# Later steps for the routing work of half batches inside the attention of an adaLN block with a mixture of experts

**Profile.** One profiled execution on the slowest core, in us unless ns is written; L12 is line 12 of the kernel. 1 busy time (PEld: TensorE's weight loads), 2 busy tenths in 40 slices (PEclk: granted clock), 3 DMA queues, 4 the chain that ended last, 5 costly groups with the idle time before them and its releaser, 6 DMA issues. The chain is left out here.

```text
span 1125.7 us, 20490 instructions
## 1 busy us (share of the span) xinstructions
PE 986.2 (88%) x5994; PEld 569.8 (51%) x5995; DVE 780.4 (69%) x2460; ACT 570.7 (51%) x938; POOL 436.4 (39%) x568
## 2 busy tenths in 40 slices
PE   4898999998999999999999877318999999999995
PEld 2454433333333333333332323317888888888884
DVE  3657688886898889988889854665555555555552
ACT  1454466664766667666576794434333333333331
POOL 1332232222225334253342445433555555555553
PEclk9999999998999999999999988558999999999998
DMA  4396295444257453664534407432444444444443
GB/s 152 123 231 159 95 156 89 68 65 110 38 112 142 61 131 73 112 142 64 136 65 151 178 27 250 198 111 52 80 80 79 83 80 82 80 81 80 81 78 51
DMA packets 85692, 118.96 MB, mean 106 GB/s; under 512 B 16017, under 2 KB 60566, under 8 KB 83958
## 3 DMA queue, kind: packets, MB, share of 16 engines
q1 hardware_dynamic: 68918, 91.03, 35.0%
q0 software_dynamic: 16704, 27.08, 13.6%
HBM read 77.02 MB, written 39.53 MB: 104 GB/s over the span
## 5 line engine op out<-in xcount | busy, mean ns | idle before, releaser
L808 ACT ACTIVATE att_prob<-att_ps 128x384 f32<-128x384 f32 (+2 forms) x384 | 303.0, 812 | 169.5 <-PE att_ps L729 166.9
L609 PE MATMUL att_ps<-att_ks,att_qs 96*128 96x512 bf16 (+3 forms) x768 | 247.3, 334 | 31.8 <-DVE att_negmax L1126 17.9
L1124 DVE CUSTOM_DVE_ANT_0 att_masked<-att_ps,mask 128x128 bf16<-128x128 f32 (+3 forms) x512 | 236.2, 482 | 17.2 <-PE att_ps L609 16.3
L729 PE MATMUL att_ps<-att_qs,att_ks 98*128 98x512 bf16 (+3 forms) x768 | 238.9, 333 | 10.0 <-ACT att_prob L808 8.2
L1002 POOL TENSOR_SCALAR_AFFINE_SELECT att_prob<-att_prob 128x256 f32<-128x256 f32 x256 | 109.2, 427 | 333.7 <-ACT att_prob L808 332.3
L609 PEld LDWEIGHTS att_ps<-att_ks,att_qs 96*128 96x128 bf16 x768 | 75.1, 98 | 248.2 <-issue 65.7
L1126 DVE TENSOR_REDUCE att_negmax<-att_ps 128x1 f32<-128x512 f32 x256 | 175.5, 686 | 28.6 <-PE att_ps L609 24.2
L706 PE MATMUL att_ps<-att_prob,att_vs 128*32 128x512 f32 (+3 forms) x1536 | 168.5, 512 | 1.4 <-POOL att_prob L1002 1.1
L1736 POOL DMA_INDIRECT exp_gb<-batch_gates,exp_batch x71 | 70.0, 986 | 164.2 <-DVE exp_y L1753 90.7
L1727 POOL DMA_INDIRECT out<-exp_y,exp_token x71 | 112.6, 1586 | 28.9 <-issue 21.4
L1770 DVE TENSOR_TENSOR exp_h<-exp_h,exp_ps 128x512 f32<-128x512 f32 x71 | 48.9, 688 | 104.9 <-PE exp_ps L1649 104.9
(11 more groups left out here) (193 smaller groups left out, 1505.0 us busy)
## 6 DMA issues: line engine op xcount, KB each, us to landing
att_qs<-q_parts SPq DMA_DIRECT2D x96, 128.0 KB, 4.6
att_ks<-k_parts SPq DMA_DIRECT2D x96, 128.0 KB, 7.2
exp_x<-x_by_expert SPq DMA_DIRECT2D x71, 129.0 KB, 2.1
wu<-in_wu SPq DMA_DIRECT2D x8, 1024.0 KB, 7.5
q_parts<-prj_parts SPq DMA_DIRECT2D x16, 384.0 KB, 2.5
k_parts<-prj_parts SPq DMA_DIRECT2D x16, 384.0 KB, 2.6
prj_x<-in_x SPq DMA_DIRECT2D x8, 512.0 KB, 5.3
rte_x<-in_x SPq DMA_DIRECT2D x8, 512.0 KB, 5.0
```

The lines of the kernel that those rows point to most:

```text
L609: return nc.tensor.matmul(ps[:, bank, 0:n], qs[g][0:PRODUCTS * DH, head, qt * P:(qt + 1) * P], ks[g][0:PRODUCTS * DH, head, k0:k0 + n], st ...
L729: ins = nc.tensor.matmul(ps[:, bank, at:at + width], ks[g][0:ROWS, head, kt * P:(kt + 1) * P], qs[g][0:ROWS, head, q0:q0 + width], start=T ...
L808: nc.scalar.activation(prob[s % 2][:, head, 0:n], ps[:, ST + 2 * (c % 2):ST + 2 * (c % 2) + 2, :].rearrange("p a n -> p (a n)")[:, 0:n], A ...
L1124: return nc.vector.tensor_tensor_reduce(masked[v][:, 0:n], ps[:, bank, 0:n], keep["mask"][:, BLK - n:], -1.0, -MASKED, ALU.add, ALU.min, out)
```

**Starting point.**

| | before |
|---|---|
| median of 3 runs, us | 1128.76 (1126.45 to 1130.81) |
| profiled execution: its time / its span, us | 1127.69 / 1125.7 |
| TensorE busy | 986.2 us, 88% |
| VectorE busy | 780.4 us, 69% |
| ScalarE busy | 570.7 us, 51% |
| GpSimd busy | 436.4 us, 39% |
| mean granted TensorE clock | 0.953 |

**Reference program.**

```python
mod = (silu(c) @ wmod).reshape(B, 6, 1, D)          # B=4, S=1024, D=256
h = layernorm(x) * (1 + ca) + sa
x = x + ga * attention(h)                            # 16 heads of 16, causal, softmax, then @ wo.T
h = layernorm(x) * (1 + cb) + sb
xn = rms_norm(h, scale)
top2 = top_k(xn @ w_router.T, 2)                     # 8 experts
moe = sum over the two: weight * down_e(u * silu(gate)),  (u, gate) = split(xn @ w_up_e.T)
x = x + gb * (moe + h)
```

**Patch.** Steps of the half batches inside the attention move. The projection of both parts, and nearly all that follows it, is done one step later; the two transposes two steps later, with the second part of the squares (35 to 37) and the first left at 33; the reciprocals of the softmax sums of half batch 0 go from step 3 to step 6, those of the others stay. No instruction is added or removed, and the ring's order follows from the tables.

```diff
-OP_AT, XT_AT, SC_AT, RK_AT = (16, 18), (32, 34), 38, 42
+OP_AT, XT_AT, SC_AT, RK_AT = (17, 19), (34, 36), 39, 43
...
 # ScalarE
-                    if rel == 25 or rel == 26:
-                        take_z(h, rel - 25)
+                    if rel == 26 or rel == 27:
+                        take_z(h, rel - 26)
                     if rel == XT_AT[0] or rel == XT_AT[1]:
                         take_transposed(h, rel // XT_AT[1])
-                    if rel == 33 or rel == 35:
-                        take_squares(h, rel // 35)
+                    if rel == 33 or rel == 37:
+                        take_squares(h, rel // 37)
...
 # GpSimd
-                    if rel == 22:
+                    if rel == 23:
                         take_rstd(h)
-                    if rel == 42:
+                    if rel == 43:
                         take_rrms(h)
...
 # VectorE
-                    if rel == 3:
+                    if rel == (3 if h else 6):
                         take_recips(h, h + (h == INSIDE), H)
...
                     if rel == 14 or rel == 15:
                         divide(h, rel - 14)
                     if rel == OP_AT[0] or rel == OP_AT[1]:
                         add_x(h, rel // OP_AT[1])
-                    if rel == 19 or rel == 20:
-                        take_stats(h, rel - 19)
+                    if rel == 20 or rel == 21:
+                        take_stats(h, rel - 20)
...
-                    if rel == 28 or rel == 30:
-                        modulate(h, (rel - 28) // 2, 0)
                     if rel == 29 or rel == 31:
-                        modulate(h, (rel - 29) // 2, 1)
+                        modulate(h, (rel - 29) // 2, 0)
+                    if rel == 30 or rel == 32:
+                        modulate(h, (rel - 30) // 2, 1)
...
```

More of the change, by code:

```diff
@@ L924, in route_at @@
                 for h, rel in halves_at(i, c):
-                    if rel == 25 or rel == 26:
-                        take_z(h, rel - 25)
+                    if rel == 26 or rel == 27:
+                        take_z(h, rel - 26)
                     if rel == XT_AT[0] or rel == XT_AT[1]:
                         take_transposed(h, rel // XT_AT[1])
-                    if rel == 33 or rel == 35:
-                        take_squares(h, rel // 35)
-                    if rel == 44 or rel == 45:
-                        take_xn(h, rel - 44)
-                    if rel == 46:
+                    if rel == 33 or rel == 37:
+                        take_squares(h, rel // 37)
+                    if rel == 45 or rel == 46:
+                        take_xn(h, rel - 45)
+                    if rel == 47:
                         take_ratio(h)
-                    if rel == 47:
+                    if rel == 48:
                         copy_xn(h)
@@ L1413, in route_at @@
                         add_x(h, rel // OP_AT[1])
-                    if rel == 19 or rel == 20:
-                        take_stats(h, rel - 19)
-                    if rel == 21:
+                    if rel == 20 or rel == 21:
+                        take_stats(h, rel - 20)
+                    if rel == 22:
                         aggregate(h)
-                    if rel == 24:
+                    if rel == 25:
                         minus_mean(h)
-                    if rel == 28 or rel == 30:
-                        modulate(h, (rel - 28) // 2, 0)
                     if rel == 29 or rel == 31:
-                        modulate(h, (rel - 29) // 2, 1)
+                        modulate(h, (rel - 29) // 2, 0)
+                    if rel == 30 or rel == 32:
+                        modulate(h, (rel - 30) // 2, 1)
                     if rel == SC_AT:
                         find_best(h)
-                    if rel == 40:
+                    if rel == 41:
                         choose(h)
@@ L1429, in route_at @@
                         take_slots(h)
-                    if rel == 41 or rel == 44:
-                        take_product(h, rel // 44)
-                    if rel == 43:
+                    if rel == 42 or rel == 45:
+                        take_product(h, rel // 45)
+                    if rel == 44:
                         positions(h)
-                    if rel == 45:
+                    if rel == 46:
                         scale_gap(h)
-                    if rel == 46 or rel == 47:
-                        add_base(h, rel - 46)
-                    if rel == 48:
+                    if rel == 47 or rel == 48:
+                        add_base(h, rel - 47)
+                    if rel == 49:
                         columns(h)
```

**Outcome.** Run time stayed within half a per cent, up by 0.31%.

| | before | after |
|---|---|---|
| median of 8 runs each, us | 1130.17 (1126.45 to 1132.18) | 1133.70 (1131.39 to 1135.33) |
| ratio after / before | | 1.0031 (95% interval 1.0019 to 1.0043) |
| profiled execution: its time / its span, us | 1127.69 / 1125.7 | 1132.59 / 1130.6 |
| mean granted TensorE clock of that execution | 0.953 | 0.950 |
| last exponential of the attention starts at, us | 683.7 | 689.2 |

What follows compares the result with a forecast made beforehand. TensorE sets the attention's pace, VectorE close behind, tied by a ring of three banks. Gains 4.0 + 1.3 + 1.5 = 6.8 us, less 0.8 us, give 1128.8 - 6.0 = 1122.8 us; range 1118 to 1127.5 us.

Steps and rivals of the forecast that it cites:

- the reciprocals of half batch 0 cost VectorE 4.1 us and TensorE 4.0 us: Attention, reciprocals of half batch 0: VectorE stands 4.12 us, TensorE 4.04 us; moving three steps later takes off 4.0 us.
- part of the lower clock behind it: TensorE after the gap at the reciprocals: slower matmuls at the lower clock cost about 1.3 us, counted as gone.
- 4 us were put inside the gap: TensorE at the reciprocals: of 7.2 us at the lower clock level, 4 lie in the gap itself.
- the waits in front of the projection (3.3 us) and the transposes (3.6 us): TensorE in the attention: one and two steps of slack should take most of both waits away.
- 1.5 us of it would come through: Waits before projection and transposes: VectorE partly catches up in them, so only a fifth to a third is gained, 1.5 us.
- 0.8 us for the projections in odd steps: Attention: projections now in odd steps, beside the weighted sums, lose 0.8 us of the gain.
- the way to a slower kernel: Twelve projection parts beside L706 delay VectorE's scores up to 1.06 us each: 12.7 against 5.3 us, 1136 us; chance 0.06.
- The moved steps leave the work as it is, so the gain can only be TensorE's idle time: Attention: gain limited to TensorE's idle time and what that does to its clock; 6.8 us before the deduction.

Runs made afterwards that it cites:

- both mends: Changed kernel with the router part back at the steps of before and a wait before each of the first four low halves: 1121.79 us, ratio 0.9928.

**Why the prediction was wrong.**

The prediction was 1122.8 us, 0.5% faster; the kernel came out at 1133.7 us against 1130.2 us, 0.3% slower.

**Main cause.** The router scores moved from step 4 to step 5 of every odd group, that is directly in front of the weighted sums of the same step. The changed kernel with the scores alone put back one step took 1125.8 us, 7.9 us less. With the scores in step 4 TensorE does them (16 matmuls, 1.90 us), then the attention's score matmuls of step 5, then the weighted sums (1.07 us). With the scores in step 5 the scores and the sums follow each other: for 3 us TensorE makes nothing for the exponential or the maxima, VectorE waits 1.95 us and ScalarE 2.65 us, and at full clock the step grows from 1.75 us to 3.17 us, while the step in front of it shrinks from 1.02 us (with the scores alone put back) to 0.37 us. In three of the five odd groups from 5 to 13 the granted clock was also at its lower level (1.2 GHz) there in the profiled execution, and the step took 4.25 to 5.27 us; in the kernel before this was so in two of the five, at 2.98 and 3.04 us. At full clock the new order costs 0.74 us in an odd group, 3.7 us in five. The other 4.2 us are not settled. A part goes with the clock, whose mean over the runs was 0.9485 with the change and 0.954 with the scores put back. A part can be a collision in groups 7 and 11, where GpSimd's product of the output weights with the gate now meets a VectorE instruction (L1387, 1.67 us instead of 0.69): they took 35.68 and 35.74 us at full clock, the others without it 34.49 us. With that product six steps later it met another VectorE instruction instead (1.23 us instead of 0.18), and the time stayed at 1132.7 us.

**Second cause.** In the last group but one VectorE's modulation, one step later, met the first low halves of the expert weights, and together they ran without a gap; one causal mask of GpSimd took 5.41 us instead of 0.41, and the weighted sums and the next exponential waited for it. With one wait put in front of each of the first four low halves the kernel took 1130.35 us, 3.3 us less by the medians (2.0 us by the ratios), and the group 36.37 us instead of 40.08. With the router part at its old steps the same wait took 4.1 us off.

Point by point:

- That the reciprocals of half batch 0 cost VectorE 4.1 us and TensorE 4.0 us, and that three steps remove it with part of the lower clock behind it (5.3 us): right. That edit alone took 4.5 us off the kernel before (3.2 to 5.6 us), and group 3 of the changed kernel is 5.9 us shorter. One reading in it was wrong: of the stretch at the lower clock, 4 us were put inside the gap. The trace of the kernel before has it from 258.1 to 264.9 us and TensorE's gap from 255.7 to 259.7 us, so 1.6 us lie in the gap and 5.2 us behind it.
- That the waits in front of the projection (3.3 us) and the transposes (3.6 us) go: right by name, but no waiting was saved. From 200 to 640 us TensorE's listed waits, without the one at the reciprocals, come to 24.8 us before and 25.5 us after, and to 24.4 us in the changed kernel with the router part put back and the wait added. That 1.5 us of it would come through, less 0.8 us for the projections in odd steps: too low. The changed kernel with both mends took 1121.8 us, and the one with the reciprocals alone moved 1125.1 us; by their ratios the later projection, norm and transposes bring 3.7 us (1 to 6 us). At full clock an even group gets 0.87 us shorter and an odd one 0.5 us longer by them, 1.9 us in all; the rest isn't placed.
- The step that failed is the sum of what the change adds. It asked which pieces now stand beside the weighted sums and named the projections alone, as its loss and as the way to a slower kernel. They do stand there: steps 7 and 9 of the even groups grow from 1.65 to 3.97 and from 1.55 to 3.19 us, and steps 6 and 8 shrink from 2.96 to 1.26 and from 2.55 to 0.92 us. Steps 6 to 12 together get 0.4 us longer in each of six even groups, 2.4 us where 0.8 us were taken off; steps 15 to 22 of the same groups win more back, 1.3 us each in groups 4 to 12. The router scores, which the same edit took from an even step to an odd one, were left out, at 7.9 us.
- "The moved steps leave the work as it is, so the gain can only be TensorE's idle time": true of the reciprocals, not of the later steps, whose gain came without fewer listed waits; and it hid the losses. In the kernel before TensorE waits 1.1 us in all for masks, and VectorE 1.0 us each time for the scores. A list of present waits doesn't show the ones that a new order makes.
- Nothing was said of group 14, where extra work (the expert weights) is threaded in beside the moved steps: it is 4.5 us longer in the profiled executions, and the added wait took off 3.3 us by the medians.

The parts add up: reciprocals -4.5, later projection, norm and transposes -3.7, scores +7.9, mask +3.3 make +3.0 us, against +3.5 us measured. The 3.7 is itself worked out from the kernel with both mends, so this tests only that the two losses add; it is uncertain by 2.6 us and the others by 1 to 2 us.

**What to carry to other kernels.**

In a pipeline that is hand-threaded by steps, the step number of a moved piece matters by its neighbours: for each moved piece, write down what stands in front of and behind it on its engine in the new step, and how long the other engines get nothing. A piece that feeds neither the exponential nor the maxima, 2 us long, was mostly covered while it stood alone between the attention's score matmuls, and was not when it stood back to back with 1 us of weighted sums. A shift of "everything by one" is several changes; run the parts alone, as here one number (39 back to 38) turned a loss of 0.3% into a gain of 0.4%.

**What the runs showed of the hardware.**

- GpSimd's mask, which reads and writes SBUF, started at 646.78 us and took 5406 ns while VectorE ran seven instructions with two SBUF inputs back to back from 646.45 us; the usual mask takes 406 ns. With a wait in front of some of these instructions the longest was 1367 ns, though VectorE again ran six of them without a gap, from 649.50 to 655.98 us. So it is shown that a mask can be held up for 5 us there, and not what lets it in.
- The other way round a VectorE product (L1387) took 1.67 us instead of 0.69 where it began 0.15 us after GpSimd's product L1042, and 0.69 us again where they were kept apart. At its other place the same GpSimd product stretched a small VectorE maximum (L1137, two SBUF inputs) from 0.18 to 1.23 us. Where L1387 began first, by 0.20 us, it took 0.69 us, and the GpSimd product 1.62 us instead of 1.26. The Trainium skill, "SBUF — State Buffer", section "Who interferes with whom", says that a VectorE instruction with two SBUF inputs contends with a GpSimd instruction that reads SBUF. In the same section it calls the shared ports an exclusive lock and says that the issue order decides who blocks. The trace agrees, with 1.67 us against 0.69 and 1.62 us against 1.26; for the mask it shows more than one instruction's worth, since five of VectorE's boundaries went by before it got in.
- The granted clock around the router scores: in each of the eight profiled executions two or three of the five odd groups from 5 to 13 have a stretch at the lower level, 20 in all. In 19 of them it begins 1.0 to 2.7 us after the first matmul of the router scores (1.9 us of work), so while TensorE runs them or just behind them. Whether they bring it about is not shown. Which groups, changes from kernel to kernel: 7 and 11 before, 5, 9 and 13 with the reciprocals alone moved. At the lower level the eight matmuls of L706 took 1.87 us instead of 1.07. So the stretch that the stall at the reciprocals had cost was not simply won: with the reciprocals alone moved, groups 4 to 13 took 1.0 us more in the profiled execution, with three such stretches instead of two.
